# Earlier loading and turning of expert weights, and a sum of two expert results on TensorE, in an attention and mixture-of-experts layer

**Profiler page.** How to read it: one execution, slowest core, us unless ns; L and a number is a source line. 1 busy time by engine, 2 the same in 40 slices (tenths; PEclk the granted TensorE clock), 3 DMA queues, 4 the chain that set the end, 5 groups by cost and what they waited for, 6 DMA issues and landing times. The chain is left out here.

```text
span 731.9 us, 13209 instructions
## 1 busy us (share of the span) xinstructions
PE 576.4 (79%) x3718; PEld 311.1 (43%) x3718; DVE 493.4 (67%) x1327; ACT 446.4 (61%) x945; POOL 245.5 (34%) x454
## 2 busy tenths in 40 slices
PE   3158899999999999999999999994059998899400
PEld 1036333333333333333333333432058888888400
DVE  3056899998998997997997988822114444344397
ACT  4014788797787786786786777882025454545233
POOL 6010010024224124124124105115525655555464
PEclk9997999999999999999999999996569999999855
DMA  1585202213213213213213211000322222212283
GB/s 29 152 245 156 66 24 85 70 46 95 69 45 111 59 38 111 60 38 112 59 38 112 56 40 54 1 1 30 89 66 58 62 65 60 69 57 63 69 221 94
DMA packets 54215, 54.46 MB, mean 74 GB/s; under 512 B 8286, under 2 KB 37514, under 8 KB 54164
## 3 DMA queue, kind: packets, MB, share of 16 engines
q1 hardware_dynamic: 48372, 44.19, 21.8%
q0 software_dynamic: 4416, 8.53, 3.4%
q10 hardware_dynamic: 1376, 1.13, 0.6%
HBM read 29.01 MB, written 24.81 MB: 74 GB/s over the span
## 5 line engine op out<-in xcount | busy, mean ns | idle before, releaser
L642 DVE TENSOR_REDUCE mneg<-s_psum 128x1 f32<-128x512 f32 x512 | 325.0, 683 | 50.8 <-PE s_psum L809 48.0
L546 ACT ACTIVATE pt<-st_psum 128x512 f32<-128x512 f32 x512 | 279.4, 598 | 71.9 <-PE st_psum L825 68.0
L809 PE MATMUL s_psum<-ks,qs 64*128 64x512 f32 x512 | 201.7, 469 | 25.4 <-DVE mneg L642 16.0
L825 PE MATMUL st_psum<-qs,ks 64*128 64x512 f32 x512 | 194.7, 456 | 5.7 <-ACT pt L546 5.3
L809 PEld LDWEIGHTS s_psum<-ks,qs 64*128 64x128 f32 x512 | 82.0, 190 | 136.1 <-DVE mneg L642 103.3
L895 PE MATMUL pv_psum<-pt,vst 128*16 128x512 f32 x1024 | 136.8, 608 | 0.0
L825 PEld LDWEIGHTS st_psum<-qs,ks 64*128 64x128 f32 x512 | 79.3, 186 | 48.6 <-ACT pt L546 38.2
L1098 ACT ACTIVATE hid<-h_psum,b1c 128x256 f32<-128x256 f32 x144 | 56.8, 472 | 67.1 <-PE h_psum L1204 67.1
L1061 POOL DMA_INDIRECT results<-res,goal_now x72 | 71.6, 994 | 34.4 <-issue 34.4
L1211 PE MATMUL y_psum<-w2t,hid 128*128 128x128 f32 x576 | 71.4, 277 | 0.0
L490 POOL DMA_INDIRECT sent<-xrow,placeu x64 | 62.3, 973 | 18.4 <-issue 18.4
(11 more groups left out here) (161 smaller groups left out, 709.4 us busy)
## 6 DMA issues: line engine op xcount, KB each, us to landing
parts<-high SPq DMA_DIRECT2D x32, 256.0 KB, 3.0
ks<-parts SPq DMA_DIRECT2D x128, 48.0 KB
qs<-parts SPq DMA_DIRECT2D x128, 48.0 KB
lot<-sent SPq DMA_DIRECT2D x37, 132.0 KB
parts<-low SPq DMA_DIRECT2D x16, 256.0 KB, 3.1
got<-results SPq DMA_DIRECT2D x16, 256.0 KB, 5.0
xres<-in_L_attn_x_dram SPq DMA_DIRECT2D x8, 256.0 KB, 6.2
pt<-in_L_ffn_W_dram SPq DMA_DIRECT2D x1, 2048.0 KB, 16.6
```

The source lines that it names most:

```text
L546: nc.scalar.activation(pt[:, n % PT_SLOTS, (g + 2) % 4, :], st_psum[:, k % ST_BANKS, :], ACT.Exp, scale=SCALE).then_inc(exp_done, 1)
L642: nc.vector.tensor_reduce(mneg[:, (n // 4) % 2, at:at + 1], s_psum[:, k % S_BANKS, :], AX_X, ALU.max, negate=True).then_inc(max_done, 1)
L809: mm(s_psum[:, k % S_BANKS, :], qs[rows, c, P * (n % 4):P * (n % 4) + P], ks[rows, c, g, :], start=True, stop=True).then_inc(s_made, 1)
L825: mm(st_psum[:, k % ST_BANKS, :], ks[rows, c, g, P * (n % 4):P * (n % 4) + P], qs[rows, c, :], start=True, stop=True).then_inc(st_made, 1)
```

**Starting point.**

| what | value |
|---|---|
| median of 3 runs | 732.13 us (729.17 to 732.66) |
| profiled execution: time / span | 733.76 us / 731.9 us |
| busy PE / DVE / ACT / POOL | 576.4 / 493.4 / 446.4 / 245.5 us |
| last `results` scatter ends, last stage begins | about 691 us |
| granted TensorE clock, 700 to 732 us | 0.50 of full speed |
| TensorE busy, 700 to 732 us | 0 us |
| VectorE busy, 700 to 732 us | 27.25 us |

**Task.**

```python
def attn(x):
    Q, K, V = (proj(Wq, bq), proj(Wk, bk), proj(Wv, bv))       # x @ W.T + b, split into 16 heads
    attn = softmax(einsum('bhqd,bhkd->bhqk', Q, K) / sqrt(8))
    return merge_heads(einsum('bhqk,bhkd->bhqd', attn, V)) @ Wo.T + bo

def ffn(tgt):
    logits = tgt @ Wr.T + br
    top_v, top_i = top_k(logits, 2)
    w = softmax(top_v)                                          # weights of the two experts
    h = relu(einsum('bsd,efd->bsef', tgt, W1) + b1)
    o = einsum('bsef,edf->bsed', h, W2) + b2
    tgt2 = sum over the two experts of w * o
    return layer_norm(tgt + tgt2) * gamma + beta

x = x + attn(layer_norm(x))
x = x + ffn(layer_norm(x))
```

**Patch.** The two transfers of expert weights and that of x of batch 1 are issued with the first loads, no longer in beat -6. The 16 weight banks are turned in beats -8 to -1 (two a beat), no longer in beats 2 to 5 (four a beat); the small constants made by `columns` move from beat -12 to -9, and ScalarE writes two of the four blank quads of `ks` after beat -10, no longer before all beats. The store of the query parts of batches 1 to 7 is issued two beats later. In the last stage TensorE multiplies the two results of a token by the identity and accumulates them in `h_psum`, and VectorE adds that to `xn2`, in place of two adds from SBUF.

```diff
--- before.py
+++ after.py
@@ -118,7 +118,7 @@
 
 def expert_weights(T):
 
-    return range(4 * (T - 2), 4 * (T - 2) + 4) if 2 <= T < 6 else ()
+    return range(2 * (T + 8), 2 * (T + 8) + 2) if -8 <= T < 0 else ()
 
 
 def tiles(b, j=0, count=TILES):
@@ -306,11 +306,14 @@
             sp.dma_start(xres[:, 0:TILES, :], x_tiles[:, 0]).then_inc(x0_loaded, 16)
             for n, w in enumerate((Wk, Wq, Wv, Wo)):
                 sp.dma_start(wraw[:, n, :], w).then_inc(w_loaded, 16)
+            sp.dma_start(xres[:, TILES:2 * TILES, :], x_tiles[:, 1]).then_inc(x1_loaded, 16)
             for n, v in enumerate((bk, bq, bv)):
                 sp.dma_start(bcols[:, n:n + 1], v.rearrange("(d a) -> d a", a=1)).then_inc(b_loaded, 16)
             sp.dma_start(borow, bo.rearrange("(a d) -> a d", a=1)).then_inc(b_loaded, 16)
             sp.dma_start(wrraw, Wr).then_inc(b_loaded, 16)
             sp.dma_start(brrow[:], br.rearrange("(a d) -> a d", a=1)).then_inc(b_loaded, 16)
+            sp.dma_start(w1raw, W1.rearrange("e (c p) d -> p (e c) d", p=P)).then_inc(w1_loaded, 16)
+            sp.dma_start(w2raw, W2.rearrange("e p f -> p e f")).then_inc(w2_loaded, 16)
 
             def store_parts(w, b):
                 sp.wait_ge(side_done, SIDE["KQ"[w], b] + 1)
@@ -344,7 +347,7 @@
                         .then_inc(shift_in, 16)
                 if (b := once(T, -13)) is not None:
                     store_parts(0, b)
-                if (b := once(T, -10)) is not None:
+                if (b := once(T, -10 if T < 0 else -8)) is not None:
                     store_parts(1, b)
                 if (q := per_quad(T, -6)) is not None and q >= QUADS:
                     load_parts(q, 0)
@@ -355,9 +358,6 @@
                         load_parts(q, 1)
                         if q + 1 < QUADS:
                             load_parts(q + 1, 0)
-                    sp.dma_start(xres[:, TILES:2 * TILES, :], x_tiles[:, 1]).then_inc(x1_loaded, 16)
-                    sp.dma_start(w1raw, W1.rearrange("e (c p) d -> p (e c) d", p=P)).then_inc(w1_loaded, 16)
-                    sp.dma_start(w2raw, W2.rearrange("e p f -> p e f")).then_inc(w2_loaded, 16)
                     sp.dma_start(b1raw, b1.rearrange("e (c p) -> (e c) p", p=P)).then_inc(b1_loaded, 16)
                     for b in range(2, B):
                         sp.dma_start(xres[:, TILES * b:TILES * b + TILES, :], x_tiles[:, b]).then_inc(x_loaded, 16)
@@ -590,11 +590,12 @@
 
             act.wait_ge(b_loaded, 96)
             act.wait_ge(ident_ready, 1)
-            for c in range(2, QUADS):
-                nc.scalar.copy(ks[:, c], ident[:, SHIFT_ROW:P:32].unsqueeze(2).to_broadcast([P, 4, S]))\
-                    .then_inc(rows_blank, 1)
             for T in range(FIRST_BEAT, LAST_BEAT + 1):
                 beat(T)
+                if T == -10:
+                    for c in range(2, QUADS):
+                        nc.scalar.copy(ks[:, c], ident[:, SHIFT_ROW:P:32].unsqueeze(2).to_broadcast([P, 4, S]))\
+                            .then_inc(rows_blank, 1)
             store_tails(act, 1)
             kept.count_turns("scalar", act, table_ready)
 
@@ -694,7 +695,7 @@
                 maxima(T, 3)
                 for kind, of in early_tasks(T):
                     take_early(kind, of)
-                if T == -12:
+                if T == -9:
                     take_columns()
                 if (b := once(T, -18)) is not None and b > 0:
                     if b == 1:
@@ -1150,11 +1151,10 @@
 
 
             def combine(b):
-                dve.wait_ge(got_in[b], 32)
+                dve.wait_ge(z1_done, b + 1)
                 at = tiles(b)
-                nc.vector.tensor_tensor(z1[:, b % 2], got[:, 0, at, :], kept.xn2[:, at, :], ALU.add).then_inc(z1_done, 1)
-                dve.wait_ge(z1_done, b + 1)
-                nc.vector.tensor_tensor(z[:, b], z1[:, b % 2], got[:, 1, at, :], ALU.add).then_inc(z_done, 1)
+                nc.vector.tensor_tensor(z[:, b], h_psum[:, b % FC, :].rearrange("p (j d) -> p j d", d=D),
+                                        kept.xn2[:, at, :], ALU.add).then_inc(z_done, 1)
                 dve.wait_ge(z_done, b + 1)
                 for j in range(TILES):
                     ins = nc.vector.bn_stats(stats3[:, b, j, :], z[:, b, j, :])
@@ -1212,6 +1212,14 @@
                                      start=(f == 0), stop=(f == FC - 1))
                         ins.then_inc(y_made, 1)
 
+            for b in range(B):
+                pe.wait_ge(got_in[b], 32)
+                if b >= FC:
+                    pe.wait_ge(z_done, b - FC + 1)
+                both = [got[:, k, tiles(b), :].rearrange("p j d -> p (j d)") for k in range(2)]
+                mm(h_psum[:, b % FC, :], ident[:], both[0], start=True, stop=False)
+                mm(h_psum[:, b % FC, :], ident[:], both[1], start=False, stop=True).then_inc(z1_done, 1)
+
 
 # ---- launch: one core; inputs and outputs as the reference has them ----
 _INS = ["L0_attn_x", "L0_attn_Wq", "L0_attn_bq", "L0_attn_Wk", "L0_attn_bk", "L0_attn_Wv", "L0_attn_bv",
```

**Predicted.** The prediction took the early part to be bound by a wait, VectorE's for x of batch 1, not by work. It summed 732 - 19 (earlier beat 6) + 1 (last stage) = 714 us, range 708 to 722.

**After the run.** The edit saved 2.7% of the run time.

The median after the change is 712.27 us (711.17 to 714.46, 10 runs) against 732.51 us before (728.81 to 734.02, 10 runs). The ratio is 0.9734, with a 95% interval of 0.9714 to 0.9753: about 20 us faster. The profiled execution after took 713.03 us, its span is 711.3 us.

A forecast was written before the change was run, and what follows sets the result against it.

The forecast's parts named there:

- A wait for x holds the kernel: Before the first maxima: VectorE sits 20.8 us until x of batch 1 lands at 42.5 us; TensorE waits 14.1 us.
- The weights are turned from 23 to 37 or 38 us: Ahead of the scores: TensorE turns all 16 weight banks from about 23 us to about 37 or 38 us.
- The term of 14.7 us: Turning of 16 weight banks, taken as 14.7 us because 16 transposes (four banks) took 3.67 us.
- 15.7 us: Six beats between first maxima and first transposed score: about 15.7 us of the 30.4 us, beside the weights' 14.7 us.
- Beat 6 near 55 us, and everything behind is shifted: First transposed score comes near 55 us instead of 74.1 us: 19 us gained, with everything behind it shifted.
- the forecast 19 us: Gain at the first transposed score, near 55 us instead of 74.1 us, taken to shift everything behind.
- +1 us in the last stage: Last stage: VectorE loses 5.5 us of adds, TensorE gains identity matmuls; loss and gain nearly cancel, +1 us.
- The way to a slower end: 4 MB of weights delay parts 17 us or more, matmuls stay 4.1 us a batch; near 738 us, slower chance 0.04.

**Why the prediction was right, and which of its terms were off.**

**The main cause.** The loads of x of batch 1 and of the expert weights stood in SyncE's program behind the transfers of the query and key parts and were issued only near 40 us; the pipeline of beats waited for both. With only these three loads issued first, and nothing else changed, the kernel went from 731.1 to 716.3 us (ratio 0.979; the whole change has 0.973). That is about four fifths of the gain. The rest, a few us, belongs to what else was changed, above all turning the weight banks before the beats and the sum on TensorE.

**"A wait for x holds the kernel": half right.** The prediction read the first loss off VectorE's 20.8 us wait for x and TensorE's 14.1 us wait for VectorE. But with x alone loaded early the time was unchanged (ratio 0.9988, interval 0.9964 to 1.0012): TensorE then waited 12.6 us for W1, the first of the two weight transfers, at the beat that turns the weights, a wait that had shown as 1.06 us before. With x alone put back late in the changed kernel the time rose by 10 us, to 722.6 us. The second wait stood behind the first on the same path, so neither has a price of its own. The forecast held because the change removes both, and its sum was made from the place of the first transposed score, not from the 14.1 us.

**"The weights are turned from 23 to 37 or 38 us": too long.** The term of 14.7 us, four times the 3.67 us of the first 16 transposes, took 11.5 us in the changed kernel, from 22.2 to 33.7 us. Already in the kernel before, the four groups of 16 transposes did not cost the same. These are the other three (the second in two parts); the last two lines are stretches of time with their length, TensorE's busy time and its granted clock as a share of full speed:

```profile
58.16 1.53 PE L928 MATMUL st_psum<-ident,pt 128*128 128x128 f32 x12
60.87 0.63 PE L928 MATMUL st_psum<-ident,pt 128*128 128x128 f32 x4 [1.18 <-DVE w1l L713]
...
64.21 3.68 PE L928 MATMUL st_psum<-ident,pt 128*128 128x128 f32 x16
...
70.11 3.28 PE L928 MATMUL st_psum<-ident,pt 128*128 128x128 f32 x16
...
52.00:56.00 4.00, 3.94 (x17) 1.00 1.03 374
...
64.00:68.00 4.00, 4.00 (x19) 0.50 0.11 40
```

With the first 3.67 us they add up to 12.8 us, which leaves 17.6 us, and not 15.7 us, of the 30.4 us from the first maxima to the first transposed score for the beats. In the changed kernel the beats took 17.7 us (34.1 to 51.8 us): the two terms were off in opposite directions. The first 16 ran at the pace of the 16 at 64.21 us, where the granted clock is 0.50, TensorE's lower level (1.2 GHz); at 52 us the clock's column reads 1.00 all the same, so here the level is read from the durations. In the changed kernel the first 12 transposes took 2.82 us, much the same pace, and the last 40 took 5.81 us, 0.15 us each: the upper level (2.4 GHz). The Trainium skill, "TensorE: Matmul & The Clock Gate", section "What's actually happening", says that half rate is the default and that activity releases it; the two paces, in a run of transposes with gaps of no more than 0.3 us, agree.

**"Beat 6 near 55 us, and everything behind is shifted": the first too careful, the second not quite so.** Beat 6, with the first transposed score, came at 51.8 us instead of 74.1 us. (The forecast's own terms, 23 + 14.7 + 15.7 us, make 53.4 us; it said 55.) Then 4.3 us were lost again before the first finished sum was copied (21.5 us from beat 6 to that copy, where the kernel before took 17.2 us), because TensorE's granted clock fell to 0.50 near 37 us, after the last weight was turned, when the beats left it one score matmul for each maximum of VectorE, with waits between; it came back near 64 us. With two transposes that no output needs put behind each of these scores the clock stayed up and the 17.2 us came back. The prediction had counted TensorE's cold clock in the last stage only. The shift that is left, 18.0 us at that copy and 18.9 us at the last scatter, met the forecast 19 us in part by luck: the early gain was larger than forecast and 4 us of it were lost again, which the forecast did not foresee.

**"+1 us in the last stage": the sign was wrong, the size small.** From the start of the last scatter to the end of the span the stage went from 41.9 to 40.2 us, and the changed kernel with the two adds put back took 714.8 us, ratio 0.9765 against 0.9734, with intervals that overlap. The forecast lies between 4.1 - 5.5 us (the matmuls of one batch delay VectorE) and 8.2 - 5.5 us (those of two). The matmuls of the first batch cost 3.8 us before VectorE could start, near the 4.1 us that were forecast. The second batch, which was perhaps to cost as much, added 0.4 us. Each batch of the loop saved 0.72 us (3.97 to 3.25 us), some 5.8 us in eight: 5.8 - 3.8 - 0.4 = 1.6 us.

**The way to a slower end** (4 MB of weights in the queue hold the parts back by 17 us) did not come about. With x early and the weights ahead of the parts in the queue, the first scores began at 29.41 us; with x early and the weights behind the parts, at 29.36 us. TensorE's matmuls in the last stage did not stay at 2.07 us either: from the third batch on they took 1.02 us, and the granted clock read 1.00 from 684 us. The price of that way was too high as well: scores at 46 us and 15.7 us of beats put the first transposed score near 62 us, still 12 us early, so that with 8 us more in the last stage the sum is 732 - 12 + 8 = 728 us, not 738 us.

**What stays open.** How much of the 20 us belongs to turning the weights ahead, as against loading them early, is known only roughly: 716.3 us with the loads alone and 714.8 us with the banks turned ahead as well, with intervals of the ratios that overlap. The second of these kernels also has the smaller edits (the later store of the query parts, the moved constants and blank quads), which no run has alone. Whether keeping the clock up in the first beats shortens the whole execution isn't shown: with the added transposes the first finished sum was copied 3.1 us earlier, but the ratio to the kernel before was 0.9737 against 0.9734. With x alone loaded early it was copied 3.5 us earlier, and the total did not show that either.

**What to carry to other kernels.**

A wait can hide behind another that ends earlier on the same path (12.6 us showed as 1.06 us here): before pricing the removal of one, ask what the engine would wait for next, and when that lands. Loads that a pipeline needs early belong ahead of chained transfers in the issuing engine's program, since that engine issues in its order: here the three loads were issued from 39.6 us on, behind those transfers. And an engine whose work is moved out of a stretch may run the rest of the stretch at a lower clock: compare the durations of equal instructions on both sides, not only the starts.

**What was not expected of the hardware.**

TensorE's clock fell in a stretch in which its records show it busy for 3.3 to 3.7 us of each 4 us (32 to 40 us, changed kernel); the busy time of the records gave no warning of it. And the column of the granted clock read 1.00 early in every execution traced while a matmul of 512 columns took 2.07 us, or 2.08 us, twice the 1.02 us that the same instruction took later with the same reading (at 17.5 and at 44.0 us of the kernel with the added transposes).
